# Longer gather bursts on GpSimd, VectorE's loop turned in front of the second Gram tile, and fewer waits on TensorE

## The edit

Three edits. (1) GpSimd's holds move: in pairs after the first, the wait for the second Gram tile of the pair before goes from gather (0, 4) to (0, 6), the one for the second lookup from (0, 11) to (0, 15), the one for the first dense layer's first half from (1, 2) to (1, 8), and the one at (1, 9) is dropped, so that the bursts between holds have 6, 9, 9 and 8 gathers. (2) VectorE's `flip` and `fill_z` of the second tile move from the end of a pair's loop body to the beginning of the next; in pair 0, `make_two(1, 2)` so comes before that `flip`. (3) TensorE waits once for both one-hots of a lookup, and most waits for a free PSUM bank before a lookup or transpose are left out. `fill_z` no longer waits for the transposes of the z that it overwrites.

```diff
                 elif (t, n) == (0, 0):
                     pool.wait_ge(gram_filled, (p - 1) * TILES + 1)
-                elif (t, n) == (0, 4):
+                elif (t, n) == (0, 6):
                     pool.wait_ge(gram_filled, p * TILES)
-                elif (t, n) == (0, 11):
+                elif (t, n) == (0, 15):
                     pool.wait_ge(s_looked, looked(p, 1))
-                elif (t, n) == (1, 2):
+                elif (t, n) == (1, 8):
                     pool.wait_ge(mlp_filled, (p - 1) * MLP_JOBS + 3)
-                elif (t, n) == (1, 9):
-                    pool.wait_ge(s_looked, looked(p, LOOK - 1))
                 else:
                     return
                 pool.sem_inc(pool_waited, 1)
...
                 dve.wait_ge(s_ext, (p * TILES + t + 1) * 2)
-                past(dve, mlp_filled, (p - 1) * MLP_JOBS + t + 1)
...
             def body(p, first, last):
                 if not first:
+                    flip(p - 1, 1)
+                    fill_z(p - 1, 1)
                     for k in range(OH, NM, LOOK_TABLES):
                         make_two(p, k)
...
                     if not last and not first and t == 0:
                         make_two(p + 1, LOOK_TABLES)
-                    flip(p, t)
+                    if t == 0:
+                        flip(p, 0)
                 if first:
                     make_two(p + 1, LOOK_TABLES)
-                fill_z(p, 1)
 
             sweep(dve, body)
+            flip(PAIRS - 1, 1)
+            fill_z(PAIRS - 1, 1)
...
                 before = [j for j in range(job) if BANK[j] == BANK[job]]
-                if before:
+                if before and not before[-1] < row_job(1, 0) <= job:
                     wait_moved(pe, p, before[-1])
-                elif not (isinstance(p, int) and p == 0):
-                    wait_moved(pe, p - 1, max(j for j in range(JOBS) if BANK[j] == BANK[job]))
...
-                    else:
-                        pe.wait_ge(s_onehot, BUILT + (p - 1) * NE + f + 1)
+                    elif m == 0:
+                        pe.wait_ge(s_onehot, BUILT + (p - 1) * NE + f + LOOK_TABLES)
```

## The program it belongs to

```python
e = jnp.stack([tbl_0[ids[:, 0]], ..., tbl_26[ids[:, 26]]], axis=1)   # (2048, 27, 128) fp32
dot = jnp.einsum('bnd,bmd->bnm', e, e)
z = dot.reshape(2048, 27 * 27)[:, idx]      # the 351 pairs i < j
h = jnp.concatenate([z, dense_ctx], axis=1) # 351 + 16 = 367 columns
h = jnp.maximum(h @ W_top1 + b_top1, 0.0)   # 512
h = jnp.maximum(h @ W_top2 + b_top2, 0.0)   # 256
y = h @ W_top3                              # (2048, 1)
```

## The kernel as it stood

| what | value |
|---|---|
| median of 3 runs | 443.7 us (435.15, 443.7, 444.75) |
| profiled execution, time | 438.56 us |
| profiled execution, span | 436.6 us |
| TensorE matmul busy | 357.4 us, 82% |
| GpSimd busy | 269.6 us, 62% |
| VectorE busy | 236.5 us, 54% |
| ScalarE busy | 142.9 us, 33% |
| mean granted TensorE clock | 0.941 of full speed |

### One profiled run, no edit

One profiled execution on the slowest core, in us unless ns is written; L12 is line 12 of the kernel. 1 busy time (PEld: TensorE's weight loads), 2 busy tenths in 40 slices (PEclk: granted clock), 3 DMA queues, 4 the chain that ended last, 5 costly groups with the idle time before them and its releaser, 6 DMA issues.

```text
span 436.6 us, 15021 instructions
## 1 busy us (share of the span) xinstructions
PE 357.4 (82%) x6218; PEld 326.2 (75%) x6218; DVE 236.5 (54%) x524; ACT 142.9 (33%) x189; POOL 269.6 (62%) x264
## 2 busy tenths in 40 slices
PE   0766559994799959996899946999689994999886
PEld 0755459993699948995699834899569984999674
DVE  4579568872258732866266731277425583473130
ACT  2677421342023421433033421134212341234223
POOL 5677536777177873777377763277727766487500
PEclk9999988998889989999899978699989998999999
DMA  7996732141031411242132322114203222111100
GB/s 172 277 254 173 168 114 83 50 137 50 22 92 43 132 49 63 59 133 54 31 92 79 102 55 59 39 42 135 52 21 98 81 88 55 27 50 51 48 5 0
DMA packets 22285, 36.42 MB, mean 83 GB/s; under 512 B 12662, under 2 KB 13310, under 8 KB 22252
## 3 DMA queue, kind: packets, MB, share of 16 engines
q1 hardware_dynamic: 13996, 19.01, 15.5%
q0 software_dynamic: 8256, 16.92, 14.7%
HBM read 35.90 MB, written 0.01 MB: 82 GB/s over the span
## 4 chain that ended last, share of the span: by engine, by line
PE 48%; DMA 29%; issue 12%; ACT 3%; DVE 3%; SPq 2%; POOLq 1%; POOL 1%; DVEq 0%
DMA rows<-in_tbl,idx 25%; PE emb_ps L720 21%; PE mlp_ps L800 8%; PE gram_ps L766 6%; DMA embT<-in_tbl 4%; PE emb_ps L756 3%; PE mlp_ps L786 3%; PE emb_ps L736 2%; DVE onehot L591 2%; PE mlp_ps L829 1%; PE mlp_ps L808 1%; PE mlp_ps L777 1%; SPq L272 1%; ACT onehot L461 1%; POOL rows L427 1%
## 5 line engine op out<-in xcount | busy, mean ns | idle before, releaser
L427 POOL DMA_INDIRECT rows<-in_tbl,idx x256 | 267.3, 1044 | 140.9 <-DMA rows<-in_tbl,idx 67.2
L720 PE MATMUL emb_ps<-onehot,parts 125*128 125x256 f32 x1280 | 170.5, 295 | 26.7 <-ACT parts L447 13.8
L720 PEld LDWEIGHTS emb_ps<-onehot,parts 125*128 125x128 f32 x1280 | 163.8, 200 | 29.9 <-ACT parts L447 14.3
L605 DVE TENSOR_SCALAR onehot<-ids_b,row_of 128x512 fp32r<-128x512 int32 x280 | 115.3, 486 | 52.1 <-PE emb_ps L720 52.1
L472 ACT ACTIVATE embT<-emb_ps 128x512 f32<-128x512 f32 x40 | 49.0, 1235 | 115.0 <-PE emb_ps L720 115.0
L766 PE MATMUL gram_ps<-embT 128*32 128x26 f32 x4096 | 46.8, 195 | 17.7 <-issue 13.3
L766 PEld LDWEIGHTS gram_ps<-embT 128*32 128x32 f32 x4096 | 41.4, 110 | 26.3 <-issue 21.9
L621 DVE COPY embT<-emb_ps 128x512 f32<-128x512 f32 x32 | 36.2, 1176 | 43.4 <-PE emb_ps L756 43.4
L756 PE MATMUL emb_ps<-ident,rows 128*128 128x128 f32 x256 | 36.4, 290 | 28.4 <-DMA rows<-in_tbl,idx 28.2
L756 PEld LDWEIGHTS emb_ps<-ident,rows 128*128 128x128 f32 x256 | 29.9, 148 | 31.4 <-issue 25.9
L627 DVE STREAM_TRANSPOSE turned<-gram_ps 128x832 f32<-128x832 f32 x16 | 16.8, 1050 | 65.7 <-PE gram_ps L766 65.7
(11 more groups left out here) (45 smaller groups left out, 119.4 us busy)
## 6 DMA issues: line engine op xcount, KB each, us to landing
ids_b<-in_ids_mm SPq DMA_DIRECT2D x8, 896.0 KB
ids_b<-in_ids_mm SPq DMA_DIRECT2D x16, 256.0 KB, 3.3
rows<-in_tbl,idx POOLq DMA_INDIRECT x256, 2.8
embT<-in_tbl SPq DMA_DIRECT2D x6, 448.0 KB
w_sb<-in_tbl SPq DMA_DIRECT2D x2, 448.0 KB
turned<-in_tbl SPq DMA_DIRECT2D x1, 560.0 KB
w_sb<-in_W_top SPq DMA_DIRECT2D x1, 512.0 KB, 5.2
turned<-in_tbl SPq DMA_DIRECT2D x1, 448.0 KB
```

Of the source, the lines that this page charges most:

```text
L427: pool.indirect_dma_start(rows[:, t, n, :], None, tables[f], bass.IndirectOffsetOnAxis(idx[:, t, f:f + 1], 0), engine_sem=gathers_written) ...
L605: last = nc.vector.tensor_scalar(onehot[:, k % OH:k % OH + LOOK_TABLES, c, :], ids_b[:, k:k + LOOK_TABLES, :], row_of[:, c:c + 1], None, A ...
L720: last = nc.tensor.matmul(emb_ps[BANK[k]][:, m * W:(m + 1) * W], parts[0:MP, f, part, c * D:(c + 1) * D], onehot[0:MP, f % OH, c, :], star ...
```

## Measured

Change in run time: -6.2%.

| | before | after |
|---|---|---|
| median | 443.9 us (10 runs) | 409.82 us (10 runs, 406.37 to 416.27) |
| ratio | | 0.9383, 95% interval 0.9316 to 0.945 |
| profiled span | 436.6 us | 405.6 us |
| mean granted TensorE clock | 0.941 | 0.978 |
| TensorE matmul busy | 357.4 us, 82% | 345.2 us, 85% |

A forecast was written before the change was run, and what follows sets the result against it. A loop through GpSimd and TensorE was taken to bound each pair; 17 us of waiting, 3 of clock and 2 at the later hold made 22 us, 443.7 to 422; predicted 421 us, between 413 and 432.

The forecast's parts named there:

- The loop bounds the kernel: GpSimd held at gather (0, 4) for the second Gram tile, TensorE waiting for the last rows: 48.1 us a pair.
- 17 us of waiting: TensorE's wait for a pair's last rows shrinks from 4.43 to about 1.7 us; seven pairs times about 2.5.
- The clock's part: Transposes and dense layer after TensorE's long wait: a shorter wait may give back some tenths a pair, 3 us in all.
- The other holds stay clear of the path: GpSimd's holds other than the one at gather (0, 4) do not delay a pair like the one examined; no size given.
- The 5 us forecast for the stalled pair: GpSimd's 7.55 us loss at gather (0, 11) in pair 5 shrinks about 5 us; counted as 2 us, not every run.
- The dropped waits lie beside the path, under 1 us: TensorE's removed waits, together with VectorE's reordering, lie beside the path and bring under 1 us.
- The counter-case: TensorE, less idle, gets a lower clock or stalls more: four more pairs late by 7.55 us, 452 us; slower: 0.03.
- VectorE's order: VectorE's reordering lies beside the path; with the dropped waits it brings under 1 us.

## Looking back

### Why the prediction was right in its direction and main term, and too small

**The loop bounds the kernel: right.** The forecast was that GpSimd, held at gather (0, 4) until the second Gram tile was done, and TensorE, waiting for the pair's last rows, set the pace, and that two gathers more ahead of the hold would take 17 us of waiting away. Waits for rows fell from 28.2 to 12.0 us, 16.2. With the four holds moved and nothing else they fell to 15.8 us and the kernel took 0.975 of the time before (median 422.8 us); with all of the change except the holds they stayed at 28.0 us and it took 0.987 (431.5 us), against 0.938 (409.8 us) for the whole. So the longer gather bursts are the main cause of the gain.

**How the sum came out.** The forecast was 22 us, all of it from the holds, with under 1 us for the rest; by the ratio the change brought 27 us of 443.7, by the medians 34. By the ratios the holds brought 11 us alone (interval 7 to 16) and 22 as the last step on top of the other two edits. Only the second is what the forecast gave them, and the 17 us of waiting match the 16.2 of the whole change, where the holds alone took 12.4 away. That the total came out inside the range is in part luck: the other edits, priced at nothing, filled what the holds alone fell short by.

**The clock's part was mis-sized: 3 us forecast, 11 measured.** The forecast took some tenths of a us a pair from four transposes that ran slow after the long wait, and named the dense layer behind them without a price from its own row. The second dense layer went from 35.5 to 27.0 us in all and the transposes from 36.4 to 34.0 (to 31.9 and 34.2 with the holds alone moved). In one pair the granted clock over the last transposes and the layer went from 0.71 to 1.00. That the idling did it is shown by the kernel before with 28 more transposes in the wait: with GpSimd's holds unchanged the layer took 3.62 us a pair instead of 4.7 to 6.1.

**"The other holds stay clear of the path": right for the change, for a reason not given.** With only the hold at (0, 4) moved to (0, 6), the hold at (0, 11) stopped GpSimd for up to 9.70 us and the time was 0.986 of that before instead of 0.975. With all the holds moved GpSimd loses next to nothing at the hold for the second lookup, now at (0, 15), outside a pair in which TensorE stalls; the two later holds were moved with it and not tested apart. The 5 us forecast for the stalled pair came: GpSimd lost 2.42 us there instead of 7.55.

**"The dropped waits lie beside the path, under 1 us": wrong, and this is the step that failed.** TensorE's edit (one wait for both one-hots of a lookup, and most waits for a free PSUM bank left out) brought about two points of the ratio, as a last step (0.958 to 0.938) and alone (0.980, 0.965 to 0.995), some 9 us each time. The forecast priced a dropped wait by the waiting that it ends. What fell in its place is idle time in which TensorE waits for nothing that the profile shows, read here as a wait for instructions: from 19.2 us before to 9.5 with TensorE's edit alone, and from 19.5 with its waits put back into the changed kernel to 15.6 in the changed kernel.

Packets of 16 KB on the instruction queue go with these stalls. Nine of them come with a pair that takes 57.4 us from release to release in place of 48 to 50 before the change, and 49.3 in place of 45 after it. The edit bears on this in two ways, and the runs do not part them. It takes out instructions, 102 of the 15,021 in the profiled execution, some 15 for each of the loop's pairs: with TensorE's edit alone the profile had no stalled pair in mid-run, while with 28 transposes more in each pair nearly every pair was one, and the time was 1.059. And it moves the last stall of such a pair behind the Gram tile that releases GpSimd. In the five profiled kernels that have this stall ahead of the release, the pair took 6 to 9 us more than its neighbours (one profile each); in the three that have it behind, 4 to 5 us more. Nine transposes more a pair, 18 instructions with no wait among them, brought the median from 409.8 to 423 us ahead of the release and 421 behind it; but they are also 1 us of work, and two of the six runs with them behind, 407.5 and 413.2 us, lie inside the range of the changed kernel's own, 406.4 to 416.3. It is not settled: the changed kernel's profile has the same 27 packets as that of the kernel before, and what makes one pair fetch anew and not the next no run shows.

**The counter-case** was a TensorE with less idle time that is granted a lower clock or stalls more often. The clock went the other way, 0.941 to 0.978. Nor did the stalls grow with the change, 19.2 to 15.6 us. But they are real: in the kernel before with 28 more transposes a pair, idling put down to "issue" at the lookups and Gram tiles is 53.3 us against 18.3.

**VectorE's order** was forecast as nothing, and nothing is shown: added to the moved holds it looks faster (0.975 to 0.958), added to TensorE's dropped waits slower (0.980 to 0.987), within overlapping intervals. It was not run alone.

### What to carry to other kernels

Where two engines wait for each other, move work from behind the hold to in front of it, and check the next hold: it becomes the one that stops. Cost a removed wait with the work that follows it, since the clock comes back there too. Look at idle time put down to "issue" together with the packets of the instruction queue before adding or removing instructions in a long loop body; filling an engine's wait with work can cost more than the wait, as here, where the clock came back and the kernel got 6% slower.

### What the hardware showed that was not expected

- The instruction queue's packets, 27 in the kernel before, 18 with TensorE's edit alone and 64 with 28 more transposes a pair, go with TensorE's idling put down to "issue" (19.2, 9.5 and 53.3 us); and a stall keeps its place in the count of instructions, not in the work: 28 transposes ahead of it moved it from the last 7 to the last 34 matmuls of the tile.
- A wait of 4.43 us on TensorE left a mean granted clock of 0.71 for the next 5.6 us; a wait of 2.57 us left it at 1.00. The length of the wait alone does not decide: in the changed kernel a wait of 3.09 us was followed by a clock of 1.00 and one of 3.20 us by 0.71, and with the holds alone moved one of 2.72 us by 0.70.
